# A graph attention kernel: ScalarE issues the requests of edge features, and SyncE fetches the fourth tile of every 22nd group instead of every 32nd

**Trace summary.** The page is one execution under the profiler, slowest core; times in us unless marked ns, Lnnn a source line. Parts: engine busy times, 40 slices in busy tenths (PEclk is TensorE's granted clock), DMA queues, the critical chain, the costliest instruction groups (busy, mean ns, idle before and its releaser), DMA issues.

```text
span 2030.1 us, 43456 instructions
## 1 busy us (share of the span) xinstructions
PE 1539.1 (76%) x10440; PEld 1273.1 (63%) x10441; DVE 1494.4 (74%) x3854; ACT 1385.7 (68%) x3718; POOL 1520.0 (75%) x1617
## 2 busy tenths in 40 slices
PE   7788888877777777777877777777777777787775
PEld 6677666656666665656666666666566656565664
DVE  5588898877777777777777777777677777777776
ACT  5598887866666666666666666666666666666664
POOL 7777777777777777777777777777777777777774
PEclk9899999998898889898798798888888899889887
DMA  8877666666665656665666666556665666666563
GB/s 263 255 209 217 185 180 180 186 179 176 168 173 167 172 166 172 168 172 163 173 168 169 168 172 170 167 168 170 165 174 166 169 169 172 167 169 174 166 170 87
DMA packets 284021, 356.56 MB, mean 176 GB/s; under 512 B 146060, under 2 KB 180571, under 8 KB 283770
## 3 DMA queue, kind: packets, MB, share of 16 engines
q0 software_dynamic: 76288, 207.72, 36.1%
q1 hardware_dynamic: 206906, 145.79, 26.3%
q10 hardware_dynamic: 576, 0.26, 0.0%
HBM read 337.62 MB, written 15.97 MB: 174 GB/s over the span
## 4 chain that ended last, share of the span: by engine, by line
POOL 21%; issue 20%; PE 20%; DMA 16%; DVE 16%; DVEq 3%; SPq 3%; ACT 1%; POOLq 0%; ACTq 0%
POOL kv L636 21%; DMA kv<-kv_table,src_idx 15%; PE psW L797 10%; DVE msg L1223 5%; DVE acc L1287 4%; PE psE L776 4%; PE psT L760 3%; DVE prod L1206 2%; DVEq L1287 2%; PE psE L718 2%; DVEq L320 1%; PE psF L768 1%; SPq L471 1%; DMA attr<-in_edge_attr_dram 1%; SPq L465 1%
## 5 line engine op out<-in xcount | busy, mean ns | idle before, releaser
L636 POOL DMA_INDIRECT kv<-kv_table,src_idx x1568 | 1483.6, 946 | 478.0 <-issue 408.2
L797 PE MATMUL psW<-msg,hot 128*128 128x136 f32 x3216 | 545.2, 320 | 439.2 <-DVE msg L1223 428.7
L797 PEld LDWEIGHTS psW<-msg,hot 128*128 128x128 f32 x3216 | 466.3, 216 | 490.5 <-issue 464.8
L1197 DVE TENSOR_TENSOR prod<-kv,psE 128x512 f32<-128x512 f32 (+1 forms) x402 | 274.0, 682 | 414.2 <-DMA kv<-kv_table,src_idx 371.1
L949 ACT ACTIVATE hot<-iota,local 128x128 f32<-128x128 f32 x1612 | 508.8, 386 | 0.0
L776 PE MATMUL psE<-w_e,attrT 128*128 128x128 f32 x3224 | 496.9, 300 | 0.0
L776 PEld LDWEIGHTS psE<-w_e,attrT 128*128 128x128 f32 x3224 | 418.4, 203 | 107.2 <-issue 107.2
L971 ACT ACTIVATE psW<-clipped 128x32 f32<-128x32 f32 x402 | 80.8, 201 | 552.5 <-DVE clipped L1217 547.7
L760 PE MATMUL psT<-ident,attr 128*128 128x128 f32 x1612 | 288.7, 310 | 17.3 <-DMA attr<-in_edge_attr_dram 15.0
L954 ACT ACTIVATE hot<-hot,one 128x512 f32<-128x512 f32 x403 | 291.0, 722 | 13.0
L1206 DVE TENSOR_TENSOR prod<-prod,psQ 128x512 f32<-128x512 f32 x402 | 276.2, 687 | 12.6
(11 more groups left out here) (131 smaller groups left out, 559.6 us busy)
## 6 DMA issues: line engine op xcount, KB each, us to landing
attr<-in_edge_attr_dram SPq DMA_DIRECT2D x403, 256.0 KB
kv<-kv_table,src_idx POOLq DMA_INDIRECT x1568, 4.2
early_xT<-kv_table SPq DMA_DIRECT2D x1536, 1.0 KB
q_near<-q_table SPq DMA_DIRECT2D x403, 32.0 KB
kv_table<-kv SPq DMA_DIRECT2D x12, 512.0 KB, 4.4
q_table<-q_stage SPq DMA_DIRECT2D x12, 384.0 KB, 4.1
hot<-in_x_dram SPq DMA_DIRECT2D x12, 256.0 KB, 5.1
xT<-in_x_dram SPq DMA_DIRECT2D x8, 384.0 KB
```

Source lines behind the costliest of these rows:

```text
L636: nc.gpsimd.indirect_dma_start(out=kv[:, g % RINGS, t, :], out_offset=None, in_=kv_table, in_offset=bass.IndirectOffsetOnAxis(ap=src_idx[: ...
L797: last = nc.tensor.matmul(psW[:, g % 2, 0:MW], hot[:, g % HOTS, t, :], msg[:, g % MSGS, t, :], start=(t == 0), stop=(t == TILES - 1))
L1197: last = nc.vector.tensor_tensor(tiles[:, 0:n, :], kv[:, u, 0:n, 0:dim], edges[:, 0:n, :], ALU.mult)
```

**Starting point.**

| | before |
|---|---|
| time, median of 3 | 2031.46 us |
| profiled execution: its time | 2031.84 us |
| profiled execution: its span | 2030.1 us |
| GpSimd, gathers of the main stage (L636) | 1568, 1483.6 us busy, 946 ns each |
| VectorE busy | 1494.4 us (74%) |
| ScalarE busy | 1385.7 us (68%) |
| TensorE matmuls busy | 1539.1 us (76%) |

**Task.**

```python
Qh = (h @ WQ).reshape(N, H, D); Kh = (h @ WK).reshape(N, H, D); Vh = (h @ WV).reshape(N, H, D)
Eh = (edge_attr @ WE).reshape(-1, H, D)
score = jnp.einsum('ehd,ehd,ehd->eh', Kh[src], Qh[dst], Eh) * inv_sqrt_d
score = jnp.exp(jnp.clip(score, -5.0, 5.0))
msg = Vh[src] * score[:, :, None]
wV = jax.ops.segment_sum(msg, dst, num_segments=N)
Z = jax.ops.segment_sum(score, dst, num_segments=N)
return _layernorm(x + (wV / (Z[:, :, None] + 1e-06)).reshape(N, H * D))
```

**Modification.** The constant `SIDE_EVERY` goes from 32 to 22: there are 17 side groups in place of 12, and SyncE fetches five or six rows in each group in place of four. The requests of edge features from the fifth group on move from SyncE to ScalarE, which issues each behind its copy of the transposed features and the marks of near rows (`mark_near`), two groups ahead of the exponentials that follow it.

```diff
-SIDE_EVERY = 32
+SIDE_EVERY = 22
@@ SyncE
             def load_attr(g):
-                if g >= ATTRS:
-                    sp.wait_ge(attr_tr, g - ATTRS + 1)
                 sp.dma_start(attr[:, g % ATTRS, :, :], edge_attr[bass.ds(edge0(g), GROUP), :]
...
             def load_side_rows(k, i):
-                per_step = P // SIDE_EVERY
+                begin, end = i * P // SIDE_EVERY, (i + 1) * P // SIDE_EVERY
...
-                first = i * per_step * TILES + TILES - 1
                 _, nodes = nc.values_load_multi_w_load_instructions(
-                    side_idx[0:1, k % 2, first:first + (per_step - 1) * TILES + 1:TILES],
+                    side_idx[0:1, k % 2, begin * TILES + TILES - 1:end * TILES:TILES],
...
-                for j in range(per_step):
-                    p = i * per_step + j
-                    sp.dma_start(side[p:p + 1, k % SIDES, :], kv_table[bass.ds(nodes[j], 1), :])\
+                for p in range(begin, end):
+                    sp.dma_start(side[p:p + 1, k % SIDES, :], kv_table[bass.ds(nodes[p - begin], 1), :])\
                         .then_inc(side_in[k % SIDES], 16)
...
-                load_attr(g)
@@ ScalarE
+            def load_attr(g):
+                act.wait_ge(attr_tr, g - ATTRS + 1)
+                act.dma_start(attr[:, g % ATTRS, :, :], edge_attr[edge0(g):edge0(g) + GROUP, :]
+                              .rearrange("(p t) d -> p t d", p=P)).then_inc(attr_in[g % ATTRS], 16)
...
                 if g + 2 < G:
                     copy_attr(g + 2)
                     mark_near(g + 2)
+                    if g + 2 + ATTRS < G:
+                        load_attr(g + 2 + ATTRS)
                 exponentials(g)
...
             for g in range(2):
                 copy_attr(g)
+                load_attr(g + ATTRS)
                 mark_near(g)
                 mark(g)
```

**Estimate beforehand.** GpSimd's gathers were taken to set the pace: 2031.5 us less 6.25 us for five gathers gives 2025.2 us, plus some tenths for VectorE, so 2025.5 us was predicted, with a range of 2020 to 2037 us.

**Outcome.** The kernel now needs 1.3% more time.

The changed kernel is slower: 2058.86 us against 2031.96 us for the kernel before on the same chip, a ratio of 1.0131 with a 95% interval of 1.0118 to 1.0144, or 26.9 us between the medians.

The account below looks back on a forecast made before the run.

Parts of the forecast that it names:

- The gathers' worth: GpSimd, main stage: five fewer gathers at 1.25 us each take 6.25 us off the path that sets the end.
- VectorE works on the fourth tile by itself in five more groups: VectorE, five more side groups: extra halves of its operations lie in its waits and add some tenths of a us.
- ScalarE's requests: ScalarE, ahead of the exponentials: issuing a request costs about 0.36 us, where it idled 1.49 us.
- SyncE's time for a group: SyncE, per group: about 4.15 us of own work becomes 4.45 to 4.95 us with 1.82 more rows, less one request.
- It should just fit: SyncE's 4.45 to 4.95 us a group would fit beside the 4.94 us that GpSimd needs.
- The strongest way to the other side: SyncE needs 5.02 us a group, sets the pace of some 385 groups, about 2055 us; slower by over 0.2%: chance 0.23.

**Why the prediction was wrong.**

**The main cause.** Fetching five or six rows in each group, in place of four, left SyncE too slow for one stage. From 200 to 400 us a group now took 4.76 us in place of 4.08, with SyncE not waiting at all. That is less than the 4.94 us that GpSimd's gathers need on average, but too much for the first third of the run. There the gathers start some 13 groups ahead, and the program lowers the lead that it allows by one group every 7. Once the lead is at that limit, eight groups must be finished while seven are gathered, so a group may take 7/8 of the gathers' 5.0 us, which is 4.38 us. Before, groups took less, 4.08; after, at 4.76, they took more, and between 350 and 700 us GpSimd issued 253 gathers where it had issued 281. The limit gives this number: 72 groups were finished in that stretch, seven gathered for eight finished makes 63, and GpSimd came to 64 groups, with the three tiles that SyncE fetched for them. Its idle time ahead of gathers grew by 32.3 us and its busy time fell by 5.4 us: 26.9 us more for the gathers, where the medians lie 26.9 us apart (2058.86 and 2031.96 us) and the two profiled spans 25.2. With the falling limit taken out of the changed kernel, so that it stays at 18 groups, and SyncE as slow as ever, it took 2026.45 us beside 2032.48 us for the kernel before; the same edit in the kernel before changed nothing (2031.86 us).

**The gathers' worth: right, within the noise.** Five gathers fewer at 1.25 us each were to save 6.25 us. By the medians the saving was 2032.48 - 2026.45 = 6.0 us with the falling limit away, and 2032.48 - 2027.13 = 5.35 us with only four rows fetched in each group (40 of the 128 rows of a tile left out). By the intervals it is 2.4 to 6.3 us and 3.5 to 7.3 us. VectorE works on the fourth tile by itself in five more groups, which was put at some tenths; that is too little for these runs to show.

**ScalarE's requests: right.** The requests of edge features, moved to ScalarE, were to cost about 0.36 us each in time that ScalarE had idle. They took 0.33 us, and with this move alone the kernel took 2032.33 us, a ratio of 1.0003 (0.9993 to 1.0012). The Trainium skill, "DMA: Bandwidth & Descriptors", section "Issuing engines are not separate DMA queues", says that requests from several engines end on the same DMA engines and that spreading them saves only the time to issue them. The run with the move alone agrees on the saving: from 200 to 400 us SyncE waited 17.5 us in place of 3.2, with as many rows to fetch, and the kernel's time stayed.

**SyncE's time for a group: right in size.** It was put at 4.45 to 4.95 us, and measured 4.76 (200 to 400 us) to 4.82 (400 to 800 us). A row costs it 0.39 us for the request and, in the two groups compared, 0.2 us for the address, so 1.82 rows are 1.07 us; less 0.41 us for the request of features that it lost, that is 0.66 us, and 4.76 - 4.08 = 0.68 us was measured (0.75 us if the 3.2 us that SyncE waited before are left out of the 4.08).

**"It should just fit": the step that failed.** The prediction took SyncE's added work to lie beside the path that sets the end. It held SyncE's time against the 4.94 us of GpSimd's steady pace, from rows between 800 and 1200 us. From 200 to 400 us GpSimd did not set the pace: the groups ran off a stock of gathered ones, at 4.08 us each, with SyncE all but full (3.2 us of waits in those 200). The other engines were hardly faster, for with the requests of features taken from SyncE 50 groups passed there in place of 49. So SyncE's added work slowed that stage, and the limit on the lead, which the prediction never looked at, turned the lateness into idle time of GpSimd. GpSimd had no slack to make that up: its gathers still came 1.25 us apart to the end, and the 28 that it had not issued between 350 and 700 us came late. Without the falling limit the work did just fit: SyncE set the pace for most of that run, and two groups of lead were left at 2000 us. The Trainium skill, "Perfetto Trace Analysis", section "Optimization Strategy", says that a kernel can have several regimes with a different most-contended engine in each. This trace agrees, for in the kernel before VectorE waited 90.1 us for gathered rows between 400 and 800 us and not at all from 200 to 400 us.

**The strongest way to the other side: near the time, by luck.** The prediction's main rival had SyncE at 5.02 us setting the pace of some 385 groups, 2055 us in all. The time came out at 2058.86, but SyncE's 4.82 us were under the 4.94 us of the gathers, and in the run without the falling limit the same 4.82 us went with 2026.45 us.

**What to carry to other kernels.**

Before work is given to an engine that has slack in the steady state, look for stages in which a stock of earlier work is used up. There another engine than in the steady state can set the pace, as here, and the slack has to be read from the waits of that stage: SyncE waited 67 us in 400 in the steady state and 3.2 us in 200 in the early stage. A rule that couples producer and consumer, such as a limit on the lead that shrinks on a schedule, suits one speed of the consumer; when a change slows the consumer, look at it anew, and compare the lead counted from the trace with the limit. A delay that only ate the stock cost nothing here (TensorE waited 380.6 us for query blocks in the run of 2026.45 us); one that held GpSimd, which had no slack, cost about its full length.

**What the runs showed of the hardware.**

A row that SyncE fetches by an address in a register costs it about 0.2 us to load the address (five rows and six compared in two groups) and 0.39 us to request 1 KB (2.32 us for six). By an estimate from these, a tile of 128 rows takes about 75 us of SyncE's time (128 times 0.59), where GpSimd's gathers of such tiles follow one another every 1.25 us. The profile's busy times leave this out, since issuing isn't counted as busy: that SyncE was full showed in its waits, which were gone (0.4 us from 400 to 800 us), and in the waits of TensorE for its query blocks (86.8 us there).
